# How many weight blocks each tile of layer 0 quantizes: 4, 8, 10, 10 becomes 6, 9, 9, 8

## The chip, the cores and the metric

The kernel runs on all 8 cores of one Trainium2 chip. Each core takes one of the 8 sequences of the batch, and no core speaks to another. The metric is device time in microseconds (us) of the slowest core, as the median of several runs. Every core has a matmul engine (PE), which has a queue of its own for weight loads (PEld), a vector engine (DVE), an activation engine (ACT), a general engine (POOL), and a queue (SP) that here only issues DMA transfers.

## The reference

Two layers run one after the other on x of shape (8, 2048, 1024). Each normalizes x and adds an attention branch and a feed-forward branch:

```python
xn = _layernorm(x, axis=-1)
x = x + _L0_attn_ref(xn, ...) + _L0_ffn_ref(xn, ...)
xn = _layernorm(x, axis=-1)
x = x + _L1_attn_ref(xn, ...) + _L1_ffn_ref(xn, ...)
```

Layer 0's attention is a score matrix `q k^T * scale`, weighted by `decay ** distance` for the later positions only, times v, times Wo. Its feed-forward branch is one 1024x1024 matrix plus a rank-16 product. Layer 1's feed-forward branch has two large matrices, W1 (4096x1024) and W2 (1024x4096), which are first made ternary:

```python
def _quantize(W):
    gamma = jnp.mean(jnp.abs(W))
    return jnp.clip(jnp.round(W / (gamma + EPS)), -1.0, 1.0)
h = jax.nn.relu(jnp.einsum('bsd,fd->bsf', x, Wq1) + b1)
out = jnp.einsum('bsf,df->bsd', h, Wq2) + b2
```

The ternary W1 and W2 don't depend on x. The kernel makes them while layer 0 runs, and layer 1 is the first to read them.

## The kernel before

The program is a row of blocks with a barrier of all engines between two of them: a setup block, the projection of layer 0, four attention tiles of layer 0, the projection of layer 1, and four attention tiles of layer 1. A tile j is 512 of the 2048 positions. `attn_tile(0, j)` (from L785) is what the change touches.

PE does four steps in a tile of layer 0, in this order, and the names below are used throughout:

- *xa* (L1113): 8 matmuls for the rank-16 branch.
- *scores* (L1130): NS groups of 8 matmuls, NS = 16, 12, 8, 4 in tiles 0 to 3. Four PSUM banks are used in turn. DVE multiplies each group with its mask into `stm` (L1010). The masks come from ACT (L1065, L1070).
- *retrieval* R0 to R7 (L1143): 8 groups of NS matmuls. It starts when DVE has done the last score product and the copy of xa (L1016). DVE evicts each group to `rt` (L1021). Four banks again, so R4 waits for DVE's eviction of R0.
- *output* groups 0 to 7 (L1182, L1191, L1195): 17 matmuls each. The first waits for the eviction of R7. DVE adds the result to `xf` (L1029). Two banks. After the eighth, POOL stores `xf`, and the barrier follows.

Beside this, every tile quantizes some of the 32 blocks ("units") of W1 and W2. A unit is two *halves* of 128x1024, and `QUC` (L813) says how many units each tile takes: units 0 to 15 are W2, 16 to 31 are W1. For one half, SP issues the load (512 KB), ACT runs two Sign activations (L1089, L1091), DVE adds the two (L1003, called the *combine* here), and SP issues the store (256 KB). The program's names for the buffers are `xbf` and `stm`.

Three rules set the order of this work:

- DVE executes one list in order, and the combines are spread in it. The list has as anchors the NS score products, the xa copy, the 8 evictions of R and the 8 output additions, NA in all. After anchor number a (from 4 on) `NH*(a-3)//(NA-7)` combines of the tile's NH halves must have been placed. A combine whose Signs aren't done holds everything behind it in the list. ACT follows the same order.
- Buffers for halves in flight: `NSL = [2, 3, 4, 4]` in tiles 0 to 3, since `stm` is still full of scores in the early tiles. At the start of a tile SP issues the loads of the first NSL halves.
- SP then goes through the halves h: wait for combine h, issue its store, wait for store h-1 to land, issue the load of half h-1+NSL. So with two buffers the load of half h+1 is issued only behind combine h, with three the load of h+2, with four the load of h+3.

Of the kernel before, what the change touches and what calls it, by code (L numbers as in the profile page):

```python
# [35 lines left out]
def build_nc():  # L36
# [748 lines left out]
    def attn_tile(layer, j):  # L785
# [24 lines left out]
            prefA.append(v0 + tot)  # L810
        totalA = tot
        if layer == 0:
            QUC = [4, 8, 10, 10]  # L813
            u0 = sum(QUC[:j])
            units_j = list(range(u0, u0 + QUC[j]))
            NH = 2 * len(units_j)
# [397 lines left out]
    for j in range(NTT):  # L1214
        attn_tile(0, j)
# [3 lines left out]
    for j in range(NTT):  # L1219
        attn_tile(1, j)  # L1220
# [85 lines left out]
```

How the kernel before makes its waits and increments, by code:

```python
        @blk.gpsimd  # L290
# [10 lines left out]
                allow_slow_non_contiguous=True)  # L301
            qgD(g, biasL[:, 0:8], bias0L)
            qgD(g, biasL[:, 8:40], b1L)
            qgD(g, biasL[:, 40:48], b2L)
            qgD(g, sc[:, C_BD:C_BD + 1], bdR)
            qgD(g, sc[:, C_OS:C_OS + 1], osR)
            qgD(g, sc[:, C_DEC:C_DEC + 1], decR)
            qg_c[0] = qgD(g, sc[:, C_LA:C_LA + 1], laR)
            for u in range(NU):
                if u == 8:
                    g.wait_ge(sV, v_comb)
                    g.tensor_reduce(sc[0:1, C_WMXR:C_WMXR + 1],
                                    sc[:, C_TMP:C_TMP + 1], axis=AX.C, op=ALU.max)
                    g.drain()
                    tb1 = qgD(g, bncS[0:1, 0:1], sc[0:1, C_WMXR:C_WMXR + 1])
                    g.wait_ge(sQg, tb1)
                    qb_mx[0] = qgD(g, sc[:, C_WMXR:C_WMXR + 1],
                                   bass.AP(bncS.tensor, 0, [[0, 128], [1, 1]]))
                if u >= 4:
                    g.wait_ge(sS, s_tok[u - 4])
                slot = (u % 4) * 2048
                qfn, _sh = gam4_q(u)
                tok = None
                for srcu, so, w in unit_srcs(u):
                    tok = qfn(g, bigA[:, slot + so:slot + so + w], srcu)
                q_gm[u] = tok
            g.wait_ge(sV, v_gred)
            g.tensor_reduce(sc[0:1, C_G12B:C_G12B + 2], sc[:, C_G12:C_G12 + 2],
                            axis=AX.C, op=ALU.add)
            g.drain()
```

## Time and profile before

| | us |
|---|---|
| median of 3 runs (lowest, highest) | 1583.07 (1582.73, 1583.4) |
| the profiled execution | 1585.55 |
| its span on core 0, the slowest | 1584.0 |
| spans of the 8 cores | 1562.3 to 1584.0 |
| PE busy on core 0 | 1232.2 (78%) |
| ACT busy | 475.3 (30%) |
| DVE busy | 418.7 (26%) |

The profiled execution is 2.48 us above the median of the runs, and 1.55 us of it lie outside the span. PE's first matmul in the four attention tiles of layer 0 starts at 372.62, 478.37, 578.18 and 676.47 us. The last of tile 3 ends at about 757.6 us. Layer 1's attention begins at 890.2 us.

A row of the timeline reads: start in us, duration in us, engine, line, operation, output<-input, shapes, count, and in brackets how long the engine sat idle before it and what ended that idle time. DMA rows of SP show when a transfer is issued, not when it lands. A row by stage reads: window, its length, then the busy time of PE, PEld, DVE, ACT and POOL, each with its number of instructions, then the granted TensorE clock, the mean busy share of the core's DMA engines, and the GB/s that they moved.

### The profile page before, as it was taken

How to read it: one execution, taken by the hardware profiler on the slowest of the kernel's cores; microseconds unless marked ns; L12 is line 12 of the kernel's file. 1: busy time of each engine (PE TensorE's matmuls, PEld its weight loads, DVE VectorE, ACT ScalarE, POOL GpSimd, SP SyncE). 2: the span in 40 equal slices, each digit the busy share in tenths (PEclk: the TensorE clock that was granted, in tenths of full speed). 3: DMA queues.
4: the chain of work that ended last, by engine and by line, in shares of the span. 5: the costliest groups of instructions: out<-in, count | busy, mean ns of one | idle time of the engine just before them, and what ended most of it. 6: DMA issues, size and time to landing. Idle time of an engine off the chain costs nothing. (4 is left out here: it accounts for less than half of the span.)

```text
span 1584.0 us, 15226 instructions; the slowest of 8 cores (1562.3 to 1584.0 us)
## 1 busy us (share of the span) xinstructions
PE 1232.2 (78%) x5332; PEld 534.8 (34%) x5440; DVE 418.7 (26%) x704; ACT 475.3 (30%) x550; POOL 69.6 (4%) x97
## 2 busy tenths in 40 slices
PE   0275289996987974847279499979997999889997
PEld 0021034442433321312134244434443444334443
DVE  1497436002324323233274200030002200031000
ACT  1564033335216527457023141013202140031400
POOL 3431100000000000000100000000000000000000
PEclk9987689998998987978689799989998999989999
DMA  8795943002226659588740653234433153221522
GB/s 194 120 168 87 136 77 54 1 0 87 80 78 201 180 175 217 163 237 224 144 76 1 166 153 133 107 133 127 141 132 133 41 170 112 110 101 54 186 107 106
DMA packets 135963, 194.43 MB, mean 123 GB/s; under 512 B 74032, under 2 KB 82256, under 8 KB 131536
## 3 DMA queue, kind: packets, MB, share of 16 engines
q1 hardware_dynamic: 108224, 138.43, 28.9%
q0 software_dynamic: 27664, 55.00, 17.9%
q8 instruction: 46, 0.75, 0.2%
q14 instruction: 29, 0.24, 0.1%
HBM read 195.57 MB, written 33.56 MB: 145 GB/s over the span
## 5 line engine op out<-in xcount | busy, mean ns | idle before, releaser
L1200 PE MATMUL pb<-bigA,wqA 128*128 128x512 bf16 x1002 | 224.8, 379 | 1.2
L1160 PE MATMUL pb<-xn,xbf 128*128 128x512 bf16 x1004 | 221.5, 380 | 1.1
L1143 PE MATMUL pb<-stm,bigB 128*128 128x512 bf16 x627 | 144.8, 390 | 29.2 <-DVE xa_bf L1016 18.2
L1101 ACT ACTIVATE bigA<-pb,biasL,sc 128x512 bf16<-128x512 f32 x128 | 99.5, 777 | 219.1 <-PE pb L1160 219.1
L1182 PE MATMUL pb<-rt,projW 128*128 128x512 bf16 x501 | 123.2, 386 | 46.3 <-DVE rt L1021 39.2
L1051 DVE SCALAR_TENSOR_TENSOR xf<-pb,biasL,xf 128x512 f32<-128x512 f32 x32 | 24.0, 750 | 479.5 <-PE pb L1200 479.5
L1160 PEld LDWEIGHTS pb<-xn,xbf 128*128 128x128 bf16 x1024 | 100.2, 98 | 121.7
L1200 PEld LDWEIGHTS pb<-bigA,wqA 128*128 128x128 bf16 x1024 | 100.2, 98 | 120.8
L1130 PE MATMUL pb<-xn 128*128 128x512 bf16 x313 | 78.6, 414 | 49.3 <-PEq L933 28.1
L681 PE MATMUL pb<-projW,xn 128*128 128x512 bf16 x503 | 112.1, 382 | 0.5
L1143 PEld LDWEIGHTS pb<-stm,bigB 128*128 128x128 bf16 x640 | 63.3, 100 | 110.3 <-issue 40.3
L443 PE MATMUL pb<-rt,idP_s 128*128 128x512 bf16 x110 | 34.4, 441 | 82.1 <-DVE rt L409 81.9
L1182 PEld LDWEIGHTS pb<-rt,projW 128*128 128x128 bf16 x512 | 47.8, 99 | 110.3 <-issue 59.7
L1089 ACT ACTIVATE statsT<-xbf,sc 128x1024 bf16<-128x1024 f32 x39 | 48.4, 1240 | 90.9 <-DMA xbf<-W2T 57.9
L1070 ACT ACT_TABLE_LOAD x3 | 3.8, 1283 | 237.2 <-DVE biascols L989 237.2
L363 ACT ACTIVATE bigA<-bigA 128x2048 bf16<-128x2048 bf16 x32 | 61.1, 1910 | 39.3 <-DMA bigA<-W2T 22.7
L1130 PE MATMUL pb<-bigA,xn 128*128 128x512 bf16 x313 | 70.7, 386 | 1.2 <-issue 1.0
L681 PEld LDWEIGHTS pb<-projW,xn 128*128 128x128 bf16 x512 | 50.5, 99 | 61.5 <-issue 2.0
L1130 PEld LDWEIGHTS pb<-xn 128*128 128x128 bf16 x320 | 33.1, 104 | 94.8 <-issue 63.1
L1191 PE MATMUL pb<-xn,wqA 128*128 128x512 bf16 x253 | 60.2, 379 | 0.2
L755 ACT CAST bigB<-pb 128x512 bf16<-128x512 f32 x64 | 37.5, 586 | 67.0 <-PE pb L681 66.8
L665 PE MATMUL pb<-xn,bigB 128*128 128x512 bf16 x250 | 55.3, 379 | 0.3
(131 smaller groups left out, 987.2 us busy)
## 6 DMA issues: line engine op xcount, KB each, us to landing
xbf<-W1qS SPq DMA_DIRECT2D x128, 256.0 KB, 2.8
wqA<-W2qS SPq DMA_DIRECT2D x32, 1024.0 KB, 4.8
xbf<-W2T SPq DMA_DIRECT2D x23, 512.0 KB, 4.7
bigA<-W2T POOLq DMA_DIRECT2D x32, 256.0 KB, 8.8
bigA<-W1T POOLq DMA_DIRECT2D x16, 512.0 KB, 9.7
xf<-xT SPq DMA_DIRECT2D x4, 2048.0 KB, 8.6
x1S<-xf POOLq DMA_DIRECT2D x4, 2048.0 KB, 8.3
xbf<-W1T SPq DMA_DIRECT2D x16, 512.0 KB, 6.0
```

The lines of the kernel that those rows point to most:

```text
L363: got = si(s.activation(bigA[:, 8192:8192 + 2048], bigA[:, slot:slot + 2048], AF.Abs, accum_out=statsT[:, u:u + 1]))
L665: got = ti(t.matmul(bank[:, :], bigB[:, 8192 + dc * 1024 + ec * 128: 8192 + dc * 1024 + (ec + 1) * 128], xn[:, p0:p0 + TS], start=(dc == 0 ...
L681: got = ti(t.matmul(bank[:, :], xn[:, p0:p0 + 128], projW[:, dc * 1024 + et * 512: dc * 1024 + (et + 1) * 512], start=(dc == 0), stop=(dc ...
L755: got = si(s.copy(pj_dst(e), bank[:, :]))
L1089: si(s.activation(qt1c(h), qldF(h), AF.Sign, scale=rcol, bias=sc[:, C_NH:C_NH + 1]))
L1101: got = si(s.activation(bigA[:, fc * 512:(fc + 1) * 512], pb[fc % 2][:, :], AF.Relu, bias=biasL[:, 48 + fc:49 + fc], scale=sc[:, C_Q4:C_Q4 ...
L1130: got = ti(t.matmul(bank[:, :], lhs, rhs, start=(ec == 0), stop=(ec == NDC - 1)))
L1143: got = ti(t.matmul(bank[:, :], bigB[:, i * 1024 + ec * 128: i * 1024 + (ec + 1) * 128], stm[:, i * 512:(i + 1) * 512], start=(n == 0), st ...
L1160: got = ti(t.matmul(bank[:, :], xbf[:, (fc % 4) * 1024 + dc * 128: (fc % 4) * 1024 + (dc + 1) * 128], xn[:, p0:p0 + TS], start=(dc == 0), ...
L1182: got = ti(t.matmul(bank[:, :], projW[:, ec * 1024 + dc * 128: ec * 1024 + (dc + 1) * 128], rt[:, ec * 512:(ec + 1) * 512], start=first, s ...
L1191: got = ti(t.matmul(bank[:, :], wqA[:, d2 * 1024 + dc * 128: d2 * 1024 + (dc + 1) * 128], xn[:, p0:p0 + TS], start=False, stop=False))
L1200: got = ti(t.matmul(bank[:, :], wqA[:, (dc % 2) * 4096 + fc * 128: (dc % 2) * 4096 + (fc + 1) * 128], bigA[:, fc * 512:(fc + 1) * 512], st ...
```

## The change

One list of four numbers changes, L813:

```diff
         if layer == 0:
-            QUC = [4, 8, 10, 10]
+            QUC = [6, 9, 9, 8]
             u0 = sum(QUC[:j])
             units_j = list(range(u0, u0 + QUC[j]))
```

Halves per tile go from 8, 16, 20, 20 to 12, 18, 18, 16. The total stays 64. The combines are spread anew in DVE's list of each tile (and the Signs in ACT's). PE's list of instructions is the same. Which matrix a tile works on shifts too: of the 20 halves of tile 2 the first 8 were W2 and the other 12 W1, and of its 18 halves now the first 2 are W2 and the other 16 W1.

DVE in tile 0, from the first score product to the fourth combine, before. L1010 are score products, L1003 combines, L1016 the copy of xa, L1021 evictions of R:

```order
L1010 TENSOR_TENSOR stm<-pb,maskb 128x512 x8
L1003 TENSOR_TENSOR xbf<-statsT 128x1024
L1010 TENSOR_TENSOR stm<-pb,maskb 128x512 x3
L1003 TENSOR_TENSOR xbf<-statsT 128x1024
L1010 TENSOR_TENSOR stm<-pb,maskb 128x512 x3
L1003 TENSOR_TENSOR xbf<-statsT 128x1024
L1010 TENSOR_TENSOR stm<-pb,maskb 128x512 x2
L1016 CAST xa_bf<-pb 16x512
L1003 TENSOR_TENSOR xbf<-statsT 128x1024
```

The end of the same stretch now, up to the sixth combine:

```order
L1010 TENSOR_TENSOR stm<-pb,maskb 128x512 x2
L1003 TENSOR_TENSOR xbf<-statsT 128x1024
L1010 TENSOR_TENSOR stm<-pb,maskb 128x512 x2
L1003 TENSOR_TENSOR xbf<-statsT 128x1024
L1010 TENSOR_TENSOR stm<-pb,maskb 128x512 x2
L1003 TENSOR_TENSOR xbf<-statsT 128x1024
L1010 TENSOR_TENSOR stm<-pb,maskb 128x512
L1016 CAST xa_bf<-pb 16x512
L1003 TENSOR_TENSOR xbf<-statsT 128x1024
```

Before, three combines (of halves 0 to 2) stand ahead of the copy of xa. Now five do (halves 0 to 4; the first two, behind 7 and 9 score products, lie above the piece shown). Likewise the last eviction of R stands behind six combines before, and behind nine now.

DVE in tile 1, from the eighth score product to the first eviction of R, before:

```order
L1010 TENSOR_TENSOR stm<-pb,maskb 128x512 x2
L1003 TENSOR_TENSOR stm<-statsT 128x1024
L1010 TENSOR_TENSOR stm<-pb,maskb 128x512
L1003 TENSOR_TENSOR xbf<-statsT 128x1024
L1010 TENSOR_TENSOR stm<-pb,maskb 128x512
L1003 TENSOR_TENSOR xbf<-statsT 128x1024
L1010 TENSOR_TENSOR stm<-pb,maskb 128x512
L1016 CAST xa_bf<-pb 16x512
L1003 TENSOR_TENSOR stm<-statsT 128x1024
L1021 TENSOR_SCALAR rt<-pb,sc 128x512
```

And now, from the ninth score product:

```order
L1010 TENSOR_TENSOR stm<-pb,maskb 128x512
L1003 TENSOR_TENSOR xbf<-statsT 128x1024
L1010 TENSOR_TENSOR stm<-pb,maskb 128x512 x2
L1003 TENSOR_TENSOR xbf<-statsT 128x1024
L1010 TENSOR_TENSOR stm<-pb,maskb 128x512
L1003 TENSOR_TENSOR stm<-statsT 128x1024
L1016 CAST xa_bf<-pb 16x512
L1003 TENSOR_TENSOR xbf<-statsT 128x1024
L1021 TENSOR_SCALAR rt<-pb,sc 128x512
```

In tile 1 the copy of xa stood behind five combines and stands behind six. The last eviction of R stood behind eleven and stands behind thirteen.

DVE in tile 3, from the fourth to the eighth eviction of R, before:

```order
L1021 TENSOR_SCALAR rt<-pb,sc 128x512
L1003 TENSOR_TENSOR xbf<-statsT 128x1024
L1003 TENSOR_TENSOR stm<-statsT 128x1024
L1021 TENSOR_SCALAR rt<-pb,sc 128x512
L1003 TENSOR_TENSOR stm<-statsT 128x1024
L1021 TENSOR_SCALAR rt<-pb,sc 128x512
L1003 TENSOR_TENSOR xbf<-statsT 128x1024 x2
L1021 TENSOR_SCALAR rt<-pb,sc 128x512
L1003 TENSOR_TENSOR stm<-statsT 128x1024
L1021 TENSOR_SCALAR rt<-pb,sc 128x512
```

And now:

```order
L1021 TENSOR_SCALAR rt<-pb,sc 128x512
L1003 TENSOR_TENSOR xbf<-statsT 128x1024
L1021 TENSOR_SCALAR rt<-pb,sc 128x512
L1003 TENSOR_TENSOR xbf<-statsT 128x1024
L1021 TENSOR_SCALAR rt<-pb,sc 128x512
L1003 TENSOR_TENSOR stm<-statsT 128x1024 x2
L1021 TENSOR_SCALAR rt<-pb,sc 128x512
L1003 TENSOR_TENSOR xbf<-statsT 128x1024
L1021 TENSOR_SCALAR rt<-pb,sc 128x512
```

In tile 3 the last eviction of R (the last L1021) stood behind eleven combines and stands behind nine. In tile 2 it stood behind thirteen and stands behind twelve. In tiles 2 and 3 nothing changes ahead of the copy of xa.

## Rows read from the trace of the kernel before

**Rows 1.** Spans and granted TensorE clock, the slowest core and the fastest.

```profile
core 0: 1584.0 us, clock 0.914
core 5: 1562.3 us, clock 0.921
```

**Rows 2.** Busy time by stage, tiles 0 to 3 of layer 0, core 0.

```profile
372.60:469.90 97.30, 91.82 (x392) 39.03 (x400) 32.23 (x61) 31.91 (x33) 0.00 (x0) 0.96 0.29 87
478.30:568.60 90.30, 78.18 (x329) 32.84 (x336) 34.16 (x61) 47.64 (x45) 0.00 (x0) 0.93 0.58 163
578.10:667.40 89.30, 65.52 (x267) 26.77 (x272) 34.11 (x57) 54.20 (x49) 0.00 (x0) 0.86 0.75 200
676.40:758.50 82.10, 51.60 (x204) 20.12 (x208) 30.91 (x49) 51.27 (x45) 0.00 (x0) 0.80 0.83 218
```

**Rows 3.** Timeline of PE where retrieval and output start or end, tiles 0 to 3.

```profile
407.46 29.47 PE L1143 MATMUL pb<-stm,bigB 128*128 128x512 bf16 x125 [2.85 <-DVE xa_bf L1016]
437.94 1.89 PE L1182 MATMUL pb<-rt,projW 128*128 128x512 bf16 x8 [1.01 <-DVE rt L1021]
468.62 0.39 PE L1195 MATMUL pb<-xa_bf,b_sb 16*128 16x512 bf16 x1
...
510.15 1.87 PE L1143 MATMUL pb<-stm,bigB 128*128 128x512 bf16 x4 [6.66 <-DVE xa_bf L1016]
...
536.60 1.89 PE L1182 MATMUL pb<-rt,projW 128*128 128x512 bf16 x8 [3.65 <-DVE rt L1021]
...
633.81 3.43 PE L1182 MATMUL pb<-rt,projW 128*128 128x512 bf16 x8 [15.39 <-DVE rt L1021]
...
722.89 3.27 PE L1182 MATMUL pb<-rt,projW 128*128 128x512 bf16 x8 [19.14 <-DVE rt L1021]
...
757.16 0.39 PE L1195 MATMUL pb<-xa_bf,b_sb 16*128 16x512 bf16 x1
```

**Rows 4.** Timeline of DVE in tile 0.

```profile
392.70 0.69 DVE L1010 TENSOR_TENSOR stm<-pb,maskb 128x512 bf16<-128x512 f32 x1 [0.44 <-PE pb L1130]
...
413.20 0.69 DVE L1003 TENSOR_TENSOR xbf<-statsT 128x1024 bf16<-128x1024 bf16 x1 [5.88 <-ACT statsT L1091]
...
437.04 0.75 DVE L1021 TENSOR_SCALAR rt<-pb,sc 128x512 bf16<-128x512 f32 x1 [2.10 <-PE pb L1143]
```

**Rows 5.** Timeline of SP (issues) and ACT (first Sign of a half) in tile 0.

```profile
405.84 0.53 SPq L171 DMA_DIRECT2D xbf<-W2T  x1
...
410.73 1.24 ACT L1089 ACTIVATE statsT<-xbf,sc 128x1024 bf16<-128x1024 f32 x1 [4.79 <-DMA xbf<-W2T]
...
414.42 0.53 SPq L171 DMA_DIRECT2D xbf<-W2T  x1
...
418.50 1.24 ACT L1089 ACTIVATE statsT<-xbf,sc 128x1024 bf16<-128x1024 f32 x1 [5.41 <-DMA xbf<-W2T]
```

**Rows 6.** Timeline of DVE in tile 1.

```profile
509.33 0.67 DVE L1016 CAST xa_bf<-pb 16x512 bf16<-16x512 f32 x1
514.48 0.69 DVE L1003 TENSOR_TENSOR stm<-statsT 128x1024 bf16<-128x1024 bf16 x1 [4.48 <-ACT statsT L1091]
...
544.88 0.69 DVE L1003 TENSOR_TENSOR xbf<-statsT 128x1024 bf16<-128x1024 bf16 x1 [3.42 <-ACT statsT L1091]
```

**Rows 7.** Timeline of DVE in tile 2, the combines of halves 11 and 12.

```profile
628.50 0.69 DVE L1003 TENSOR_TENSOR stm<-statsT 128x1024 bf16<-128x1024 bf16 x1 [1.39 <-ACT statsT L1091]
...
632.31 0.69 DVE L1003 TENSOR_TENSOR xbf<-statsT 128x1024 bf16<-128x1024 bf16 x1 [2.45 <-ACT statsT L1091]
```

**Rows 8.** Timeline of DVE in tile 3, the combines of halves 8 and 10.

```profile
714.94 0.69 DVE L1003 TENSOR_TENSOR xbf<-statsT 128x1024 bf16<-128x1024 bf16 x1 [2.66 <-ACT statsT L1091]
...
721.39 0.69 DVE L1003 TENSOR_TENSOR stm<-statsT 128x1024 bf16<-128x1024 bf16 x1 [1.10 <-ACT statsT L1091]
```

**Rows 9.** DMA issues in the four tiles: count, KB each, median us to landing.

```profile
xbf<-W2T SPq DMA_DIRECT2D x23, 512.0 KB, 4.7
...
xbf<-W1T SPq DMA_DIRECT2D x16, 512.0 KB, 6.0
```

## The prediction

> **What bounds the kernel now.** I looked at the cores first: core 0 is the slowest and a fast core ends 22 us sooner [rows 1], so the sum is made on core 0. Then the stages, since the change touches only tiles 0 to 3 of layer 0. Their windows last 97.3, 90.3, 89.3 and 82.1 us, with PE busy 91.8, 78.2, 65.5 and 51.6 us, while the share of the DMA engines rises from 0.29 to 0.83 [rows 2]. So tile 0 is bound by PE almost alone, and from tile to tile something else takes over. The timeline of PE says what. In each tile PE stops twice, once ahead of R0 for DVE's copy of xa and once ahead of output group 0 for the last eviction of R: 2.85 and 1.01 us in tile 0, 6.66 and 3.65 in tile 1, 15.39 and 19.14 ahead of the output in tiles 2 and 3 [rows 3]. The named DVE instructions are short. What makes them late is DVE's list: a combine that waits for its Signs holds everything behind it, and the Signs wait for the load [rows 4, 5]. The combines ahead of those two places therefore set when PE goes on.
>
> From output group 0 on a tile runs at PE's pace: in tile 0 from 437.94 to 469.01, 31.07 us [rows 3]. In tile 3 the same 8 groups take 34.66 us (722.89 to 757.55), since the first 8 matmuls took 3.27 us instead of 1.89 and two evictions came late. So the question in each tile is when the copy of xa and the eviction of R7 are done, counted in combines.
>
> **Tile 0: more halves through two buffers.** With two buffers the load of a half is issued behind the combine of the half before. One turn, from rows: combine at 404.62 (the load at 405.84 is issued 1.22 us behind it), first Sign 4.89 us after the issue; the next turn 4.08 us (414.42 to 418.50) [rows 5]. The middle is 4.45 us. From the first Sign to the combine it is 2.47 us (410.73 to 413.20) [rows 4, 5]. A turn is 1.22 + 4.45 + 2.47 = 8.1 us, and 7.8 to 8.6 with the two landings.
>
> The list now wants combine 1 behind the ninth score product, which DVE starts at 392.70 [rows 4], so combine 1 is at about 393.3 (its load was issued at the start of the tile). Combine 4 comes three turns later, at 417.7. Behind it stand the last score product and the copy of xa (0.6 us each), and PE starts 0.82 us after the copy, as in tile 1 (509.33 to 510.15) [rows 3, 6]: R0 at 419.8 instead of 407.46. So the stop of 2.85 us grows to some 15. Retrieval itself takes 29.6 us from there (407.46 to 437.04, slow first matmuls within it), to 449.4. But the eviction of R7 now stands behind combine 8, seven turns after combine 1: 450.3. The eviction is at 450.9 and the output 0.9 us later (437.04 to 437.94 before), at 451.8 instead of 437.94: **+13.9 us**. The last three combines (458, 466, 475) fall ahead of output additions that come later than they, so they cost nothing. If that cover went, each would cost its lateness only. Bounds by the turn: at 7.8 us retrieval and combine 8 end together and output starts at 449.5, +11.6; at 8.6 us it starts at 454.9, +17.
>
> **Tile 1.** Three buffers; each load is issued two combines behind, so two halves take about 9 us. The copy of xa moves from behind combine 4 to behind combine 5, which the trace has at 514.48 behind the copy at 509.33 [rows 6]. Nothing ahead of it makes combine 5 sooner, its load depends on combine 3. So the copy is at 515.1 and R0 at 515.9 instead of 510.15, +5.8. Retrieval has three quarters of tile 0's matmuls and needs some 22.5 us, to 538.4. The eviction of R7 moves from behind combine 10 to behind combine 12, at 544.88 [rows 6]: eviction 545.5, output at 546.4 instead of 536.60, +9.8. PE then has been idle for almost 8 us instead of 3.65. Before, the first 8 output matmuls took 1.89 us behind 3.65 us of idleness and 3.43 us behind 15.39 [rows 3]. I take the slow start, +1.5: **+11.3 us** (9.8 without it; 8 to 13 with a combine 12 that comes 1.5 us sooner or later).
>
> **Tile 2.** Up to the copy of xa the list is the same. The eviction of R7 moves from combine 12 (632.31) to combine 11 (628.50) [rows 7], −3.8 us. Six halves that were W2 are W1 now, whose loads land in 6.0 us by the median against 4.7 [rows 9]; part of that difference is the later, fuller tiles. With four buffers a load's lateness comes in once per four combines, so about twice 0.4. I take **−3.0 us**, with −5 to −1 as bounds.
>
> **Tile 3.** The eviction of R7 moves from combine 10 (721.39) to combine 8 (714.94) [rows 8]. Output starts at 716.5 instead of 722.89, −6.4. The output groups then have one combine between two additions where before there were sometimes two, so the late evictions should go: 31.07 plus the slow start 1.4 instead of 34.66, −2.1. **−8.5 us**, bounds −10.5 and −6.4.
>
> **The sum.** +13.9 + 11.3 − 3.0 − 8.5 = +13.7 us. The gap of some 9 to 10 us at each barrier and all of layer 1 stay: no half is left for later, and the loads of a new tile wait for stores long landed. The profiled execution would go from 1585.55 to 1599.3, the median from 1583.07 to **1596.8 us**. The ends of all bounds give 11.6 + 8 − 5 − 10.5 = +4 and 17 + 13 − 1 − 6.4 = +23; that all go one way is unlikely, so the range is +5.5 to +20, 1588.5 to 1603.
>
> A transfer time from a page: the Trainium skill ("DMA: Bandwidth & Descriptors", section "Anatomy of one DMA — SWDGE (gpsimd) path") gives 2.0 us plus the bytes at 436 GB/s, for another way of issuing than SP's, which makes an estimate of 3.2 us for 512 KB; the rows have 4.1 to 4.9 us, and they decide.
>
> **The rivals.**
>
> *Loads in tile 0 are quick (5%).* The share of the DMA engines there is 0.29 [rows 2], so nothing but latency holds a load. With 1.2 us less per load a turn is 6.9 us: combine 4 at 414.0, R0 at 416.1, retrieval done at 445.7, output at 446.6, +8.7. The total is +8.5, 1591.5 us. Against it: no load issued alone in tile 0 landed under 4 us [rows 5]. By the page's 3.2 us this is what would come.
>
> *The late tiles gain far more, and the kernel is faster (5%).* In tiles 2 and 3 the DMA engines are at 0.75 and 0.83 [rows 2], so the pace of the combines (3.4 to 4 us) may be set by their crowding rather than by order and latency, and crowding depends on what all cores do at that time. If the pace fell by 1.2 us per half, the R7 eviction would come 12 × 1.2 = 14 us sooner in tile 2 and 9 × 1.2 = 11 us in tile 3, with PE's own floor ending the gain at about the 15.39 and 19.14 us it waits there now. The point from which this beats the losses in tiles 0 and 1 is 13.7 / (12 + 9) = 0.65 us per half; at 0.8 the time is 1580. Against it: the same number of halves is in flight at once as before, and only their number falls.
>
> *The waits in tiles 0 and 1 are absorbed (4%).* PE's queues of banks could hide a late copy of xa, if retrieval were not bound to it. Then only tiles 2 and 3 change and the time is 1583 − 11.5 = 1571.5. Against it: both waits are in the trace already at their small size [rows 3], and R0 writes the bank that the copy reads, so nothing can run ahead.
>
> *Worse than forecast (10%).* Tile 0's loads have the turn of 8.6 us with the denser traffic, and tile 1's combines fall behind as well (six combines earlier in the list press on three buffers): +17 + 13 − 1 − 6.4, up to 1605.
>
> **How the numbers follow.** The forecast has 76%, the rivals 5, 5, 4 and 10. The range 1588.5 to 1603 holds the forecast's own spread and the quick loads; the two faster rivals and half of the worst lie outside. A change under 0.2% (3.2 us) can't be told from none. Faster takes the second and third rival, less what of them ends near zero: 7%. Same: 3%. Slower: 90%.
>
> **What would show it.** In the changed profile PE's stop ahead of R0 should be about 15 us in tile 0 and 12 in tile 1; tile 0's output should start some 79 us after the tile's first matmul (65.3 before) and tile 1's some 68 us (58.2); ahead of the output PE should wait near 12 us in tile 2. In tile 3 it may still wait some 16, since retrieval ends sooner too. DVE's longest waits should be for the Signs ahead of combines 2 to 4 in tile 0. The prediction is wrong if combines in tile 0 come faster than every 7 us, if R0 starts before combine 4, or if tile 3 gives back more than 11 us.

## The result and the profile after

The changed kernel takes 1600.31 us (median of 10 runs, lowest 1596.62) where the kernel before, run beside it, takes 1586.13. The ratio is 1.0097, with a 95% interval of 1.0079 to 1.0116, or 12.5 to 18.4 us on 1583. The forecast was 1596.8, +13.7 us. Some executions of an 8-core program run disturbed, and the ratio leaves them out.

The slowest core of the profiled execution is now core 5, with 1598.3 us. Which core is slowest says little: the first matmul of tile 0 starts at 360 to 374 us on the cores of the kernel before and at 357 to 372 us on those of the changed one, and the slowest core is one that starts late. So the stages are compared as medians over the 8 cores, worked out from the timeline of PE on each. All times are from the first matmul of the tile (us):

| | tile 0 | tile 1 | tile 2 | tile 3 |
|---|---|---|---|---|
| R0 starts, before | 34.9 | 31.3 | 24.2 | 13.2 |
| R0 starts, after | 47.6 | 36.9 | 24.1 | 12.6 |
| output starts, before | 65.4 | 56.1 | 53.5 | 45.7 |
| output starts, after | 80.4 | 67.8 | 49.9 | 38.8 |
| last matmul, before | 96.4 | 87.2 | 86.8 | 81.4 |
| last matmul, after | 111.8 | 100.7 | 82.7 | 72.3 |
| difference | +15.4 | +13.5 | −4.1 | −9.1 |
| forecast | +13.9 | +11.3 | −3.0 | −8.5 |

From the first matmul of tile 0 to the first of the next stage the mean core takes 402.3 us before and 416.6 after, +14.3. (The medians are 404.8 and 415.3, so one profiled execution of each kernel leaves some us open.) The gaps between tiles are 9.3 to 9.7 us in both kernels, the one behind tile 3, up to PE's next matmul, is 19.8 in both.

Busy time by stage, tiles 0 to 3 on core 5, the counterpart of [rows 2] (window, length, busy PE, PEld, DVE, ACT, POOL, clock, DMA share, GB/s):

```profile
370.60:485.00 114.40, 95.90 (x400) 39.67 (x400) 34.45 (x64) 41.10 (x41) 0.00 (x0) 0.88 0.36 102
494.20:598.10 103.90, 80.59 (x336) 33.16 (x336) 35.18 (x63) 52.41 (x49) 0.00 (x0) 0.87 0.59 157
607.20:690.30 83.10, 67.55 (x272) 27.06 (x272) 32.12 (x55) 49.49 (x45) 0.00 (x0) 0.86 0.71 196
699.30:772.50 73.20, 53.03 (x208) 20.08 (x208) 27.42 (x45) 41.81 (x37) 0.00 (x0) 0.81 0.73 201
```

On core 5 PE's busy time in tile 0 is 4 us above the 91.8 of [rows 2], though its instructions are the same, and the granted clock of that stage is 0.88 where it was 0.96. This core is on the high side: over the eight cores the median busy time of tile 0 goes from 92.2 to 92.8 us only, and the clock from 0.96 to 0.90. So the greater length of the tile is nearly all idleness. The timeline of PE on core 5 has the stops, as [rows 3] had them:

```profile
417.69 30.20 PE L1143 MATMUL pb<-stm,bigB 128*128 128x512 bf16 x128 [15.11 <-DVE xa_bf L1016]
450.93 3.57 PE L1182 MATMUL pb<-rt,projW 128*128 128x512 bf16 x8 [3.04 <-DVE rt L1021]
...
531.75 22.59 PE L1143 MATMUL pb<-stm,bigB 128*128 128x512 bf16 x96 [13.12 <-DVE xa_bf L1016]
564.23 3.57 PE L1182 MATMUL pb<-rt,projW 128*128 128x512 bf16 x8 [9.89 <-DVE rt L1021]
...
656.53 3.57 PE L1182 MATMUL pb<-rt,projW 128*128 128x512 bf16 x8 [7.72 <-DVE rt L1021]
...
739.09 3.57 PE L1182 MATMUL pb<-rt,projW 128*128 128x512 bf16 x8 [14.62 <-DVE rt L1021]
```

The stop ahead of R0 in tile 0 went from 2.85 to 15.11 us. In tile 1 it went from 6.66 to 13.12, and the one ahead of the output from 3.65 to 9.89. These compare core 5 with core 0; as medians over the cores the last of them went from 1.6 to 7.0. Why is seen in DVE's timeline in tile 0, from combine 1 to the eviction of R7 (counterpart of [rows 4]):

```profile
390.96 0.68 DVE L1003 TENSOR_TENSOR xbf<-statsT 128x1024 bf16<-128x1024 bf16 x1
...
399.14 0.69 DVE L1003 TENSOR_TENSOR xbf<-statsT 128x1024 bf16<-128x1024 bf16 x1 [4.64 <-ACT statsT L1091]
...
407.25 0.69 DVE L1003 TENSOR_TENSOR xbf<-statsT 128x1024 bf16<-128x1024 bf16 x1 [6.00 <-ACT statsT L1091]
...
415.56 0.69 DVE L1003 TENSOR_TENSOR xbf<-statsT 128x1024 bf16<-128x1024 bf16 x1 [5.86 <-ACT statsT L1091]
416.26 0.69 DVE L1010 TENSOR_TENSOR stm<-pb,maskb 128x512 bf16<-128x512 f32 x1
416.87 0.67 DVE L1016 CAST xa_bf<-pb 16x512 bf16<-16x512 f32 x1
...
449.43 0.69 DVE L1003 TENSOR_TENSOR xbf<-statsT 128x1024 bf16<-128x1024 bf16 x1 [4.13 <-ACT statsT L1091]
450.04 0.74 DVE L1021 TENSOR_SCALAR rt<-pb,sc 128x512 bf16<-128x512 f32 x1
```

DVE stands idle ahead of combines 2, 3 and 4, with score products queued behind them; PE's last score matmul ends at 402.6, 13 us before combine 4. The copy of xa follows combine 4 by 1.3 us, and the eviction of R7 follows combine 8 by 0.6 us. From combine 1 (390.96) to combine 8 (449.43) it is seven turns in 58.5 us, 8.35 each.

### The profile page after: what moved, and what is told of

The parts are those of the page before. It is cut to its first block and busy times, and to the rows that moved or that the text cites. A ratio compares the mean times of both kernels' runs of the same rounds, so it can differ in the third digit from the quotient of the medians.

```text
span 1598.3 us, 15334 instructions; the slowest of 8 cores (1574.1 to 1598.3 us)
## 1 busy us (share of the span) xinstructions
PE 1246.4 (78%) x5440; PEld 534.9 (33%) x5440; DVE 419.4 (26%) x704; ACT 475.2 (30%) x550; POOL 68.5 (4%) x97
## 5 line engine op out<-in xcount | busy, mean ns | idle before, releaser
L1143 PE MATMUL pb<-stm,bigB 128*128 128x512 bf16 x640 | 148.6, 395 | 45.1 <-DVE xa_bf L1016 37.4
L1182 PE MATMUL pb<-rt,projW 128*128 128x512 bf16 x512 | 127.9, 395 | 39.8 <-DVE rt L1021 35.3
L443 PE MATMUL pb<-rt,idP_s 128*128 128x512 bf16 x112 | 32.7, 419 | 82.0 <-DVE rt L409 81.7
L1089 ACT ACTIVATE statsT<-xbf,sc 128x1024 bf16<-128x1024 f32 x42 | 52.1, 1241 | 110.6 <-DMA xbf<-W2T 85.9
L1191 PE MATMUL pb<-xn,wqA 128*128 128x512 bf16 x256 | 63.9, 395 | 0.0
```

The source lines that it names most:

```text
L1089: si(s.activation(qt1c(h), qldF(h), AF.Sign, scale=rcol, bias=sc[:, C_NH:C_NH + 1]))
L1143: got = ti(t.matmul(bank[:, :], bigB[:, i * 1024 + ec * 128: i * 1024 + (ec + 1) * 128], stm[:, i * 512:(i + 1) * 512], start=(n == 0), st ...
L1182: got = ti(t.matmul(bank[:, :], projW[:, ec * 1024 + dc * 128: ec * 1024 + (dc + 1) * 128], rt[:, ec * 512:(ec + 1) * 512], start=first, s ...
L1191: got = ti(t.matmul(bank[:, :], wqA[:, d2 * 1024 + dc * 128: d2 * 1024 + (dc + 1) * 128], xn[:, p0:p0 + TS], start=False, stop=False))
```

## The experiments

Ten kernels ran. Each ratio is to the kernel before, run beside it. The theory was the prediction's: PE waits for the copy of xa and the eviction of R7, these wait in DVE's list behind combines, and the combines come at a pace that the number of buffers sets. Rivals were that the halves themselves (transfers, Signs) are the bound wherever they stand, or that something global is.

**Tiles 0 and 3 alone.** `QUC = [6, 8, 10, 8]`.

> Units per tile 6, 8, 10, 8: tiles 0 and 3 have the counts of the changed kernel, tiles 1 and 2 those of the kernel before. Theory (each tile's time is set by which combine stands ahead of the copy of xa and of the eviction of R7): tile 0 loses 14 to 15 us, tile 3 gives back 8.5 to 9, tiles 1 and 2 stay within 1 us of before. Together +5 to +7 us, a ratio near 1.004. Rival (the loss comes from moving halves forward at all, or from a more crowded DMA, wherever it is): tiles 1 and 2 change as well and the sum is near +14.

Ratio 1.0063 (1.0041 to 1.0086), which is +10 us (6.5 to 14) where I expected +5 to +7. In the profiled execution the stage takes 7.1 us longer on the mean core. Tile by tile, in medians over the cores: 96.4 to 112.1, 87.2 to 90.4, 86.8 to 86.2, 81.4 to 71.7. Tiles 0 and 3 moved nearly as forecast (+15.7 and −9.7). Tile 1 grew by 3 us, more than the 1 us expected, with the same number of halves. The traces show where: the load of its half 3 is issued 19.8 us into the tile instead of 18.8 and its first Sign starts 5.3 us after that issue instead of 4.4, so combine 3 comes at 28.0 us instead of 25.6, and R0 2 us later (medians over the cores). No run says why the loads and stores there are slower behind a tile 0 of 12 halves.

**Tiles 1 and 2 alone.** `QUC = [4, 9, 9, 10]`.

> Units per tile 4, 9, 9, 10: tiles 1 and 2 have the counts of the changed kernel, tiles 0 and 3 those of before. Theory: tile 1 loses 11 to 13.5 us, tile 2 gives back 3 to 4, tiles 0 and 3 stay: +8 to +10 us, a ratio near 1.006. With the run of 6, 8, 10, 8 the two differences add up to that of the changed kernel (about +15). Rival: no additivity, the two halves of the change together cost much more or much less than 15 us.

Ratio 1.0044 (1.0025 to 1.0062). Tile 1 went to 98.3 us (+11.1), tile 2 to 83.9 (−2.9), tiles 0 and 3 stayed at 96.4 and 81.7. Over the whole stage the mean core takes 7.1 us longer in the run before this and 8.1 in this one, 15.2 together, against the 14.3 of the changed kernel (by medians 4.2 and 6.3, against 10.5). So the two parts add up, and no common cause is needed.

**Two buffers in tile 1.** The kernel before, with one number changed:

```diff
-            NSL = [2, 3, 4, 4][j]
+            NSL = [2, 2, 4, 4][j]
```

> The kernel before, but with two buffers for halves in tile 1 instead of three. Theory (a turn through two buffers is issue 1.2 us, landing 4.5 to 5 us, Signs and combine 2.5 us, one after the other): a combine every 8.1 to 8.6 us in tile 1, R0 about 12 us later, output about 36 us later, and the tile some 50 to 57 us longer: near 1637 us. Rival (the pace in tile 1 is set by the traffic of all cores or by DVE's list, not by buffers): the tile grows by less than 15 us.

1638.56 us, ratio 1.0328 (1.03 to 1.0357). The median tile 1 takes 139.3 us instead of 87.2. DVE on the slowest core, combines 1 to 5 of tile 1:

```profile
494.85 0.68 DVE L1003 TENSOR_TENSOR xbf<-statsT 128x1024 bf16<-128x1024 bf16 x1
503.22 0.69 DVE L1003 TENSOR_TENSOR xbf<-statsT 128x1024 bf16<-128x1024 bf16 x1 [4.82 <-ACT statsT L1091]
511.29 0.69 DVE L1003 TENSOR_TENSOR xbf<-statsT 128x1024 bf16<-128x1024 bf16 x1 [6.67 <-ACT statsT L1091]
519.46 0.69 DVE L1003 TENSOR_TENSOR xbf<-statsT 128x1024 bf16<-128x1024 bf16 x1 [6.77 <-ACT statsT L1091]
527.85 0.69 DVE L1003 TENSOR_TENSOR xbf<-statsT 128x1024 bf16<-128x1024 bf16 x1 [6.41 <-ACT statsT L1091]
```

A combine every 8.1 to 8.4 us, as in tile 0. R0 starts 12.1 us later and the output 36.1, as forecast. The turn is a matter of the buffers, not of the tile.

**Which of the two places decides in tile 0.** The changed kernel, with two combines moved in tile 0:

```diff
+            if j == 0:
+                for h in (4, 3):
+                    vplan.remove(("q", h))
+                    vplan.insert(vplan.index(("xa", 0)) + 1, ("q", h))
```

> The changed kernel, but in tile 0 the combines of halves 3 and 4 stand behind the copy of xa instead of ahead of it. This tells the two places in tile 0 apart. Theory (of the two, the eviction of R7 behind combine 8 is the one that decides, and combine 8 comes when its seven turns of 8.1 us are over, whatever stands ahead of xa): R0 starts some 10 to 12 us sooner, about 36 us into the tile, but output still starts about 80 us into it and the tile still takes 110 to 114 us. The time stays within 2 us of the changed kernel's. Rival (PE's stop ahead of R0 is what costs, and it is made good one for one): output starts near 70 us and the time falls by about 10 us.

The ratio to before is 1.0088 (1.0064 to 1.0113), the changed kernel's within its interval. PE in tile 0 on the slowest core, whose first matmul is at 376.43:

```profile
410.84 13.97 PE L1148 MATMUL pb<-stm,bigB 128*128 128x512 bf16 x64 [1.95 <-DVE xa_bf L1021]
431.60 16.30 PE L1148 MATMUL pb<-stm,bigB 128*128 128x512 bf16 x64 [6.79 <-DVE rt L1026]
456.51 3.57 PE L1187 MATMUL pb<-rt,projW 128*128 128x512 bf16 x8 [8.61 <-DVE rt L1026]
```

R0 starts 34.4 us into the tile (34.1 on the median core, instead of 47.6), but PE then stops within retrieval for 6.79 us and ahead of the output for 8.61. The median core starts the output at 79.1 us and ends at 112.2 (80.4 and 111.8 in the changed kernel). The stage takes 418.0 us on the mean core, against 416.6. So the large stop that the trace shows ahead of R0 in tile 0 costs nothing by itself; the chain of turns to combine 8 sets the end.

**Combines where they are due.** Units 6, 9, 9, 8 as in the changed kernel, with the even spread replaced by a table of times (us from the tile's start):

```diff
-                want = min(NH, (NH * (a - 3)) // (NA - 7)) if a >= 4 else 0
+            anc_t = [(1.0, ("xa", 0))]
+            anc_t += [(4.6 + 1.73 * (i + 1), ("st", i)) for i in range(NS)]
+            tr = 4.6 + 1.73 * NS + 3.0
+            anc_t += [(tr + 0.2157 * NS * (ec + 1), ("R", ec)) for ec in range(8)]
+            to = tr + 0.2157 * NS * 8 + 2.0
+            anc_t += [(to + 3.88 * (dc + 1), ("res", dc)) for dc in range(8)]
+            LAND = [4.6, 5.2, 5.8, 5.8][j]
+            tq = []
+            for h in range(NH):
+                if h < NSL:
+                    tq.append(12.5 + 2.5 * h)
+                else:
+                    tq.append(max(tq[h - NSL + 1] + 1.3 + LAND + 2.5, tq[h - 1] + 2.5))
+            vplan = [e for _, e in sorted(
+                anc_t + [(tq[h] + 0.5, ("q", h)) for h in range(NH)],
+                key=lambda p: p[0])]
```

and with ACT's mask i+3 placed behind score product i. The figures of the table are my settings, taken from the trace of before: there a score group lasts 1.73 us and an output group 3.88. The landings of 4.6 to 5.8 are estimates near the medians of [rows 9].

> Units per tile as in the changed kernel (6, 9, 9, 8), but the combines are placed in DVE's list where they are due by a small table of times, the copy of xa stands first, and ACT's masks run up to three score groups ahead of the Signs. Theory (PE stops only since combines that aren't due yet stand ahead of the copy of xa and the eviction of R7): PE's stops ahead of retrieval and output shrink to under 5 us each, and a tile ends when its last combine or PE is done: about 98, 88, 75 and 62 us from the first matmul to the last in tiles 0 to 3, where the changed kernel has 112, 101, 83 and 72. The time falls to about 1556 to 1565 us, a ratio to before near 0.985. Rival (the halves themselves are the bound, by DMA or by Signs, and the order only shows it): the lengths of the tiles stay within 4 us each of the changed kernel's and the time stays near 1597.

1542.29 us, ratio 0.9722 (0.9704 to 0.9741), faster than forecast. The tiles take 93.9, 83.6, 69.6 and 54.5 us. PE on the slowest core, the last piece of each kind in tiles 0 to 3:

```profile
407.19 27.79 PE L1145 MATMUL pb<-stm,bigB 128*128 128x512 bf16 x128 [1.12 <-DVE stm L1012]
437.04 1.89 PE L1184 MATMUL pb<-rt,projW 128*128 128x512 bf16 x8 [2.07 <-DVE rt L1023]
...
508.68 23.72 PE L1145 MATMUL pb<-stm,bigB 128*128 128x512 bf16 x96 [3.34 <-DVE stm L1012]
533.41 1.89 PE L1184 MATMUL pb<-rt,projW 128*128 128x512 bf16 x8 [1.01 <-DVE rt L1023]
...
596.05 15.66 PE L1145 MATMUL pb<-stm,bigB 128*128 128x512 bf16 x64 [2.87 <-DVE stm L1012]
613.70 1.89 PE L1184 MATMUL pb<-rt,projW 128*128 128x512 bf16 x8 [1.99 <-DVE rt L1023]
...
678.18 3.48 PE L1184 MATMUL pb<-rt,projW 128*128 128x512 bf16 x8 [2.82 <-DVE rt L1023]
```

No stop shown is above 3.4 us, and none of these two kinds on any core above 5.3, with the same halves, buffers and transfers. The combines themselves come hardly sooner: in tile 0 combine 8 is at 76.4 us instead of 78.9 and the last one at 102.2 instead of 103.7 (medians), while PE's last matmul comes at 93.9 instead of 111.8. So the halves were not the bound in the changed kernel.

**The other two edits alone.** The changed kernel with the copy of xa first and the masks ahead, combines where they were:

```diff
+            vplan.remove(("xa", 0))
+            vplan.insert(0, ("xa", 0))
-            splan = []
+            splan = [("m", i) for i in range(min(3, NS))]
             for e in vplan:
-                if e[0] == "st":
-                    splan.append(("m", e[1]))
+                if e[0] == "st" and e[1] + 3 < NS:
+                    splan.append(("m", e[1] + 3))
```

> The changed kernel with two of the three edits of the run with due places: the copy of xa first in DVE's list, and ACT's masks up to three groups ahead of the Signs. The combines stay where the changed kernel has them. Theory (the places of the combines make the gain): little moves, 0 to 6 us faster than the changed kernel, about 1592 to 1598 us. Rival (masks held up behind Signs in ACT's order, or the late copy of xa, made the stops): most of the 55 us come back, near 1545 us.

1608.82 us, ratio 1.0124 (1.0106 to 1.0141), where I expected 0 to 6 us faster than the changed kernel. By the ratios it is 4 us slower than the changed kernel, with intervals that overlap (1.0079 to 1.0116 there); the stage takes 6.3 us longer on the mean core. In any case the two edits bring nothing back. Tile 0 takes 116.2 us. ACT and DVE on the slowest core, whose tile starts at about 377 us:

```profile
392.02 0.81 ACT L1072 ACTIVATE maskb<-Bcs,biascols,ld_cols 128x512 f32<-128x512 f32 x1 [0.91 <-DVE stm L1012]
392.91 1.24 ACT L1091 ACTIVATE statsT<-xbf,sc 128x1024 bf16<-128x1024 f32 x1
...
397.67 1.24 ACT L1091 ACTIVATE statsT<-xbf,sc 128x1024 bf16<-128x1024 f32 x1
```

```profile
400.14 0.69 DVE L1005 TENSOR_TENSOR xbf<-statsT 128x1024 bf16<-128x1024 bf16 x1 [2.87 <-ACT statsT L1093]
```

Masks three groups ahead stand ahead of the Signs, and each waits for a score product to free its buffer. Combine 1 comes 23.1 us into the tile, 2.8 later than in the changed kernel (390.96 − 370.64 = 20.3), and all later turns with it. On the median core the output starts 83.6 us into the tile, 3.2 later.

**Due places alone.** As the run with due places, without those two edits.

> Units 6, 9, 9, 8, combines at their due places, but the copy of xa behind the score products as in the changed kernel, and ACT's masks in the same order as DVE's products. With the run that had the other two edits alone (masks ahead, xa first: 8 us slower than the changed kernel) this splits the gain of 54 us. Theory (the places make the gain): 1543 to 1556 us, with PE's stops ahead of the output under 5 us and those ahead of retrieval up to 4 us longer than with all three. Rival (all three are needed together, a mask held up behind Signs holds the score products instead): over 1570 us.

1546.23 us, ratio 0.9711 (0.968 to 0.9742). The stage takes 361.1 us on the mean core, where it is 357.7 with all three edits and 416.6 in the changed kernel. The places make the gain, all of it within what the ratios can tell.

**Before's counts, due places.** `QUC = [4, 8, 10, 10]`.

> Units per tile as in the kernel before (4, 8, 10, 10), combines at their due places, copy of xa first, masks ahead. Now a tile should last as long as PE's own work or its last combine, whichever is later. From the run with 6, 9, 9, 8 and due places: a unit is worth 16.5 us in tile 0, 9 in tile 1, about 7 in tiles 2 and 3, and the last combines came at 101.6, 89.5, 64.4 and 63.7 us against PE's ends at 93.8, 84, 69 and 56. With 4, 8, 10, 10: 94, 84, 71 and 78 us, 2 us more than with 6, 9, 9, 8: 1541 to 1548 us. Rival (the change of counts is bad in itself, whatever the order): before's counts are again some 14 us faster, near 1528 us.

1558.13 us, ratio 0.9793 (0.9761 to 0.9826), a miss by 10 us. So the due places, with the two small edits, help before's counts too, by 2.1%: there as well the even spread and not the halves set the time. PE's last matmul of tile 3 comes as early as with 6, 9, 9, 8 (55.9 us), but the last combine doesn't. On the slowest core:

```profile
709.13 0.39 PE L1197 MATMUL pb<-xa_bf,b_sb 16*128 16x512 bf16 x1
```

```profile
738.84 0.69 DVE L1005 TENSOR_TENSOR stm<-statsT 128x1024 bf16<-128x1024 bf16 x1 [3.36 <-ACT statsT L1093]
```

That combine starts 29.7 us behind PE's last matmul of the tile (709.13), and the next stage starts 39.6 us behind PE's last matmul on the median core, where it is 22.7 with 6, 9, 9, 8. I had counted about 7 us per unit in tile 3, 3.5 per combine; from the fourth (675.79) to the last of 20 it is 3.9. And I had expected tiles 0 and 1 to give back 7.6 and 5.5 us, the lateness of their last combines in the 6, 9, 9, 8 run. With their gaps they gave back 2.0 and 1.6: in tile 0 the gap is 9.4 instead of 10.6 and the tile itself 0.8 shorter. Most of that lateness falls into the 9.4 us that the store of `xf` and the barrier take anyway. With due places the changed counts are the better ones, by 11 us by the ratios, whose intervals don't overlap (the stage takes 373.9 us against 357.7): the sign of this change depends on the order around it.

**Two other divisions, due places.** `QUC = [5, 9, 10, 8]` and `[6, 9, 10, 7]`.

> Units 5, 9, 10, 8 with due places. By the same arithmetic 94, 89.5, 71 and 64 us, 6 us less than with 6, 9, 9, 8: 1534 to 1538 us, the fastest of all so far. If the counts don't matter once the order is right it is at 1542 as well.

> Units 6, 9, 10, 7 with due places and the other two edits. A late last combine is covered by the store of xf and the barrier (about 8 us) in tiles 0 to 2, where 6 units in tile 0 cost only 1 to 2 us more than 5. In tile 3 it isn't: with 8 units the next stage starts 3 us late. So 7 units there should give back 3 us, and tile 0 cost 1 to 2: 1538 to 1543 us, the same as 5, 9, 10, 8 or up to 2 us faster. If a unit still costs 16 us in tile 0, it is at 1548 or above.

1542.88 us, ratio 0.9697 (0.9678 to 0.9716), and 1544.46 us, ratio 0.971 (0.9668 to 0.9753). The expected 6 us for the first didn't show: with 0.9722 for 6, 9, 9, 8 the three can't be told apart, and the stage takes 357.8 us with 5, 9, 10, 8 and 357.7 with 6, 9, 9, 8. The second is 1.5 us above the range that I gave. The lowest ratio is that of 5, 9, 10, 8 with due places, 3.0% faster than before and 4% faster than the changed kernel.

## Why the prediction was right

**What bounds.** The step that PE's stops come from combines ahead of two places in DVE's list was shown: in the changed kernel, moving only the combines took the ratio from 1.0097 to 0.9711, 61 us, and left stops of at most 4 us ahead of the output.

**Tile 0, +13.9, measured +15.4.** The turn was put at 8.1 us and is 8.35 in the changed kernel (8.25 in tile 1 with two buffers), which makes 1.5 us over seven turns; combine 1 came 0.3 us sooner than forecast. The forecast had R0 47.2 us into the tile and output at 79.2; measured 47.6 and 80.4. That the eviction of R7 and not the copy of xa decides was shown by moving combines 3 and 4. It is a close thing in the sum too: there retrieval is done 0.9 us before combine 8.

**Tile 1, +11.3, measured +13.5.** R0 moved by 5.6 us (5.8 forecast), output by 11.7 (9.8). The 9.8 was read on core 0, which isn't typical here: in the kernel before its output starts 58.2 us into the tile where the median core's starts at 56.1, and the 68.0 us that the forecast had for after are the 67.8 measured. Seen on the median core, combine 12 comes 2 us later than in the kernel before (66.3 us into the tile instead of 64.2), which the forecast had put at nothing. The slow start of the output is there, 3.57 us for the first 8 matmuls. The run with 4, 9, 9, 10 gave +11.1, so part of the 13.5 belongs to what tile 0 leaves behind; 6, 8, 10, 8 had +3 with no more halves. That cause is open.

**Tiles 2 and 3, −3.0 and −8.5, measured −4.1 and −9.1.** Output moved by −3.6 and −6.9 us (−3.0 and −6.4 forecast). The deduction of 0.8 us for the slower loads of W1 in tile 2 wasn't needed: combine 11 comes at 48.4 us on the median core in both kernels. The 6.0 and 4.7 us of [rows 9] are of one pair of buffers, filled in different tiles; in the other pair (`stm`) the same view of before has 5.4 us for both matrices.

**The sum.** +13.7 forecast, +14.2 by the medians and 12.5 to 18.4 by the interval. The four tiles, each as a median, add up to +15.7. The forecast was 1.5 and 2.2 us low in the two losses and 1.1 and 0.6 us low in the two gains, which partly cancel, so that the total is within 1 us is partly luck.

**The rivals.** Quick loads in tile 0 are refuted by the turns of 8.1 to 9.0 us. The estimate of 3.2 us worked out from the Trainium skill ("DMA: Bandwidth & Descriptors", section "Anatomy of one DMA — SWDGE (gpsimd) path"), whose figures are for another way of issuing, doesn't hold for these loads: on core 5 of the changed kernel the median load of tile 0 lands 4.4 us after its issue. That the late tiles gain far more didn't happen with this order. That waits are absorbed came out wrong as stated, but is half true of R0: 13 us of its lateness cost nothing beyond what combine 8 costs.

**Where the signs were off.** I expected near 12 us of waiting ahead of the output in tile 2; the slowest core has 7.72 and core 0 has 11.08. The other signs came: about 15 us ahead of R0 in tile 0 on all cores (14.9 to 15.9), 10 to 14 in tile 1 (12 expected), 14.5 to 17.1 ahead of the output in tile 3 (16 expected). The lengths of the tiles are the better test, since a stop moves with what comes before it.

## What to carry to other kernels

When side work is woven into an in-order list of a busy engine, the place of each piece against its due time can cost far more than its amount: here an even spread put pieces ahead of work that was ready, and putting them at due times read from a trace gave 61 us with the changed counts (and 33 us, together with the two small edits, with before's), where moving whole units between stages took 15 us in one order and gave 11 in the other. To price such a shift, count turns: what must stand ahead of the instruction that the bottleneck waits for, times the turn that the number of buffers sets. And look past the last matmul of a stage, since a side chain that ends late is hidden by a store up to a point and costs in full beyond it.

## What the runs showed of the hardware

The first matmuls behind a stop ran at about half speed on some starts and at full speed on others. On the slowest core of the changed kernel the first 8 of the output took 3.57 us in all four tiles, even behind a stop of 3.04 us, where before 3.65 us of idleness left them at 1.89 [rows 3]. The other cores show that this is no rule for such stops: in tile 0 of the changed kernel core 1 stopped for 3.27 us and core 3 for 3.06, and both took 1.89, though each had stood for 15.8 us ahead of R0 as well. In tile 3 of the run with due places all eight cores stopped for 2.6 to 2.8 us; three then took 1.89 us, five 2.35 to 3.48. In the two kernels and the run with due places, every start behind a stop under 2 us took 1.89, and every one behind 6 us or more took 3.2 or more (where all eight matmuls are in the trace). In between, neither the stop's own length nor a long stop before it tells what the restart costs; up to 1.7 us is at stake each time.
